# Expert lookup: two threshold comparisons as relus on ScalarE, and the applications in a row behind the search

### What does this kernel compute?

```python
q = (xn @ wq.T).reshape(B, N, 2, HEADS, DIM_KEY).transpose(2, 0, 1, 3, 4)
sim = jnp.einsum('pbnhd,hkpd->pbnhk', q, keys)
sx, ix = jax.lax.top_k(sim[0], TOPK)
sy, iy = jax.lax.top_k(sim[1], TOPK)
all_scores = (sx[..., :, None] + sy[..., None, :]).reshape(B, N, HEADS, TOPK * TOPK)
all_indices = (ix[..., :, None] * NUM_KEYS + iy[..., None, :]).reshape(B, N, HEADS, TOPK * TOPK)
scores, pk = jax.lax.top_k(all_scores, TOPK)
indices = jnp.take_along_axis(all_indices, pk, axis=-1)
wd = table_down[indices]
wu = table_up[indices]
h = jnp.einsum('bnd,bnhkd->bnhk', xn, wd)
h = jax.nn.gelu(h, approximate=False) * jax.nn.softmax(scores, axis=-1)
out = jnp.einsum('bnhk,bnhkd->bnd', h, wu)
```

### What was edited?

The compares of `pos16` with the run starts and of the offsets with the ranks leave VectorE. ScalarE computes `short = relu(start - number)` for each of 15 thresholds (128x128 each; the threshold is a bias per partition) and then `past = relu(1 - short)` over all of them at once. For whole numbers that is 1 where the number has reached the threshold and 0 otherwise; threshold 0 is a constant row of ones. The second comparison reads TensorE's sum in `ps_turn` directly, so that the cast into `off16` is gone. `past` has two buffers, one for each comparison, and the two threshold tables become 128x16.

VectorE now does the six applications 2 to 7 in a row behind the search. Behind them come the columns (three operations, with the three weight operations between), the first product, the rows and the second product. On ScalarE the widening of the key steps moves from ahead of the row and column copies to behind the exponential. On TensorE the sum of the offsets (16 products) moves from behind block 3 to behind block 7, ahead of the second product. The core of the diff:

```diff
-    pos16, off16 = t.sb("pos16", [P, P], F16), t.sb("off16", [P, P], F16)
+    pos16 = t.sb("pos16", [P, P], F16)
-    past = t.sb("past", [P, TOP, P], F16)
+    short, past = ([t.sb(f"{n}{side}", [P, TOP, P], F16) for side in range(2)] for n in ("short", "past"))
...
                     pick(i - 2, 3, 4)
-                if keys:
-                    wait(pe, c_past, i, 1)
-                    wait(pe, c_tt, i - 1, 1)
-                    for a in range(TOP):
-                        last = mm(ps_t[:, 3, :], m.scaled[:, a, :], past[:, a, :] if a else pos16[:, :],
-                                  start=(a == 0), stop=(a == TOP - 1))
-                    last.then_inc(c_off.sem, 1)
                 if finish:
                     pick(i - 2, 4, 5)
                 if ahead:
                     sims(i + 1, 3, 4)
                 if finish:
                     pick(i - 2, 5, NP)
+                if keys:
+                    wait(pe, c_past, i, 1)
+                    wait(pe, c_over, i - 1, 1)
+                    wait(pe, c_tt, i - 1, 1)
+                    for a in range(TOP):
+                        last = mm(ps_t[:, 3, :], m.scaled[:, a, :], past[0][:, a, :] if a else pos16[:, :],
+                                  start=(a == 0), stop=(a == TOP - 1))
+                    last.then_inc(c_off.sem, 1)
+                if finish:
                     wait(pe, c_w, i - 2, NP)
                     wait(pe, c_oc, i - 3, 1)
                     if spread:
...
+
+            def compare(i, side, number, starts, c_missing, c_reached):
+
+                for a in range(1, TOP):
+                    last = nc.scalar.activation(short[side][:, a, :], number, ACT.Relu, scale=-1.0,
+                                                bias=starts[:, a:a + 1])
+                last.then_inc(c_missing.sem, 1)
+                wait(act, c_missing, i, 1)
+                nc.scalar.activation(past[side][:, 1:, :], short[side][:, 1:, :], ACT.Relu, scale=-1.0,
+                                     bias=1.0).then_inc(c_reached.sem, 1)
...
                     wait(act, c_val, i, 1)
                     nc.scalar.copy(key[:, :, 1:, :].rearrange("p s a h -> p s h a"),
                                    idx[:, :, :].rearrange("p (s h) a -> p s h a", s=2)).then_inc(c_key.sem, 1)
-                    wait(act, c_rise, i, 1)
-                    nc.scalar.copy(m.steps[:, :, :, :].rearrange("p s a (h k) -> p (s a h) k", k=TOP),
-                                   rise[:, :, :, :].rearrange("p s a h -> p (s a h)").unsqueeze(2).broadcast_to(
-                                       [P, 2 * TOP * PH, TOP])).then_inc(c_wide.sem, 1)
                 if spread:
                     wait(act, c_turn, i - 1, 1)
                     nc.scalar.copy(rowX[:, :, :], ps_t[:, 0, :].unsqueeze(2).broadcast_to([P, P, RL]))
...
                     nc.scalar.copy(wlX[:, :, :], ps_wl.unsqueeze(2).broadcast_to([P, P, JL])).then_inc(c_tc.sem, 1)
                 if keys:
+                    wait(act, c_pos, i, 1)
+                    compare(i, 0, pos16[:, :], m.first, c_short, c_past)
                     wait(act, c_below, i, 1)
                     nc.scalar.activation(e[:, :, :], e[:, :, :], ACT.Exp).then_inc(c_e.sem, 1)
+                    wait(act, c_rise, i, 1)
+                    nc.scalar.copy(m.steps[:, :, :, :].rearrange("p s a (h k) -> p (s a h) k", k=TOP),
+                                   rise[:, :, :, :].rearrange("p s a h -> p (s a h)").unsqueeze(2).broadcast_to(
+                                       [P, 2 * TOP * PH, TOP])).then_inc(c_wide.sem, 1)
+                    wait(act, c_off, i, 1)
+                    compare(i, 1, ps_t[:, 3, :], m.rank, c_less, c_over)
                 if ahead:
                     copy_sims(i + 1)
...
-            vec.wait_ge(zeroed, 1)
+            for side in range(2):
+                v.memset(past[side][:, 0, :], 1.0).then_inc(zeroed, 1)
+            vec.wait_ge(zeroed, 3)
-            def weigh(i, between):
-
-                wait(vec, c_e, i, 1)
-                ch.start(v.tensor_reduce(den[:, :], e[:, :, :], AXX, ALU.add))
-                between(FILLED + 1)
-                ch.wait()
-                ch.start(v.reciprocal(den[:, :], den[:, :]))
-                between(FILLED + 2)
-                ch.wait()
-                v.tensor_tensor(wgt[:, :].rearrange("p (n k) -> p n k", n=PH), e[:, :, :],
-                                den[:, :].unsqueeze(2).broadcast_to([P, PH, TOP]), ALU.mult).then_inc(c_dec.sem, 1)
+            def runs_product(i):
+
+                wait(vec, c_past, i, 1)
+                wait(vec, c_wide, i, 1)
+                wait(vec, c_turn, i - 1, 1)
+                v.tensor_tensor(prod[:, 0, :, :], past[0][:, :, :], m.steps[:, 0, :, :], ALU.mult)
+
+            def weigh(i, step):
+                if step == 0:
+                    wait(vec, c_e, i, 1)
+                    ch.start(v.tensor_reduce(den[:, :], e[:, :, :], AXX, ALU.add))
+                elif step == 1:
+                    ch.wait()
+                    ch.start(v.reciprocal(den[:, :], den[:, :]))
+                else:
+                    ch.wait()
+                    v.tensor_tensor(wgt[:, :].rearrange("p (n k) -> p n k", n=PH), e[:, :, :],
+                                    den[:, :].unsqueeze(2).broadcast_to([P, PH, TOP]), ALU.mult)
+
+            def ranks_product(i):
+                wait(vec, c_over, i, 1)
+                v.tensor_tensor(prod[:, 1, :, :], past[1][:, :, :], m.steps[:, 1, :, :], ALU.mult).then_inc(c_dec.sem, 1)
...
-                ch.link(v.tensor_copy(pos16[:, :].rearrange("p (h k) -> p h k", h=PH), pos[:, :, :]))
+                v.tensor_copy(pos16[:, :].rearrange("p (h k) -> p h k", h=PH), pos[:, :, :]).then_inc(c_pos.sem, 1)
-
-                v.tensor_tensor(past[:, :, :], pos16[:, :].unsqueeze(1).broadcast_to([P, TOP, P]),
-                                m.first[:, :, :], ALU.is_ge).then_inc(c_past.sem, 1)
-                wait(vec, c_past, i, 1)
-                wait(vec, c_wide, i, 1)
-                wait(vec, c_turn, i - 1, 1)
-                v.tensor_tensor(prod[:, 0, :, :], past[:, :, :], m.steps[:, 0, :, :], ALU.mult)
-                fill(2)
-                wait(vec, c_off, i, 1)
-                ch.link(v.tensor_copy(off16[:, :], ps_t[:, 3, :]))
-                ch.start(v.tensor_tensor(past[:, :, :], off16[:, :].unsqueeze(1).broadcast_to([P, TOP, P]),
-                                         m.rank[:, :, :], ALU.is_ge))
-                fill(3)
-                ch.wait()
-                v.tensor_tensor(prod[:, 1, :, :], past[:, :, :], m.steps[:, 1, :, :], ALU.mult)
+                for g in range(2, NP):
+                    fill(g)
...
-            def spread_out(i):
-                wait(vec, c_tc, i, 1)
-                wait(vec, c_p, i - 1, NP)
+            def columns(i, step):
-                ch.link(v.tensor_tensor(runs(0), over_runs(colX),
-                                        m.iota[:, 0:JJ].rearrange("p (g j) -> p g j", j=JL).unsqueeze(1).broadcast_to(
-                                            [P, P, JJ // JL, JL]), ALU.is_equal))
-                ch.link(v.tensor_tensor(runs(1), runs(0), over_runs(wlX), ALU.mult))
-                v.tensor_tensor(runs(0), runs(0), over_runs(whX), ALU.mult)
+                if step == 0:
+                    wait(vec, c_tc, i, 1)
+                    wait(vec, c_p, i - 1, NP)
+                    ch.start(v.tensor_tensor(
+                        runs(0), over_runs(colX),
+                        m.iota[:, 0:JJ].rearrange("p (g j) -> p g j", j=JL).unsqueeze(1).broadcast_to(
+                            [P, P, JJ // JL, JL]), ALU.is_equal))
+                elif step == 1:
+                    ch.wait()
+                    ch.start(v.tensor_tensor(runs(1), runs(0), over_runs(wlX), ALU.mult))
+                else:
+                    ch.wait()
+                    v.tensor_tensor(runs(0), runs(0), over_runs(whX), ALU.mult)
+
+            def rows(i):
...
-            WEIGH, FIND, SPREAD = 2, 12, 2
-            FILLED = 4
+            def last_part(i, keys, spread):
+                for step in range(3):
+                    if spread:
+                        columns(i - 1, step)
+                    if keys:
+                        weigh(i, step)
+                if keys:
+                    runs_product(i)
+                if spread:
+                    rows(i - 1)
+                if keys:
+                    ranks_product(i)
+
+            WEIGH, FIND, SPREAD = 2, 9, 2
...
-                    fill(FILLED)
-                    base = part(weigh, i, base, WEIGH, fill)
-                    fill(NP - 1)
-                if spread:
-                    part(spread_out, i - 1, base, SPREAD)
+                part(last_part, i, base, WEIGH * keys + SPREAD * spread, keys, spread)
...
-    m.first, m.rank = a.sb("first", [P, TOP, P], F16), a.sb("ranks", [P, TOP, P], F16)
```

(15 more changed lines are left out.)

### Where does the old version spend its time?

One profiled execution on the slowest core, in us unless ns is written; L12 is line 12 of the kernel. 1 busy time (PEld: TensorE's weight loads), 2 busy tenths in 40 slices (PEclk: granted clock), 3 DMA queues, 4 the chain that ended last, 5 costly groups with the idle time before them and its releaser, 6 DMA issues. The chain is left out here.

```text
span 4017.3 us, 91830 instructions
## 1 busy us (share of the span) xinstructions
PE 3661.8 (91%) x36043; PEld 2372.1 (59%) x36043; DVE 3287.4 (82%) x11039; ACT 2207.8 (55%) x2509; POOL 199.3 (5%) x294
## 2 busy tenths in 40 slices
PE   5899789999999999999999966999999999999989
PEld 4699743343433333333333345777777777777778
DVE  4277557888888888888888449999999999999994
ACT  2166443777778787878787813444444434444332
POOL 0311210000000000000000000000000000000000
PEclk8799886999999999999999988999999999999989
DMA  3699651010101010100100030000000000000000
GB/s 141 267 358 365 202 161 43 1 19 2 19 1 19 2 19 1 14 6 6 15 1 1 1 136 8 14 13 13 13 13 14 16 13 14 13 13 13 14 11 12
DMA packets 83224, 201.93 MB, mean 50 GB/s; under 512 B 13984, under 2 KB 55200, under 8 KB 69728
## 3 DMA queue, kind: packets, MB, share of 16 engines
q1 hardware_dynamic: 72944, 162.02, 12.9%
q0 software_dynamic: 8496, 27.15, 1.8%
q10 hardware_dynamic: 1536, 9.31, 0.6%
HBM read 148.42 MB, written 50.03 MB: 49 GB/s over the span
## 5 line engine op out<-in xcount | busy, mean ns | idle before, releaser
L1153 DVE TENSOR_REDUCE mxc<-sq 128x1 f32<-128x512 f32 (+3 forms) x2304 | 1397.9, 642 | 249.2 <-PE sq L1208 145.6
L1075 ACT ACTIVATE pT<-st,abias_pair 128x1024 f32<-128x1024 f32 (+1 forms) x1152 | 1223.9, 1067 | 345.1 <-PE st L1226 199.2
L1208 PE MATMUL sq<-ka,qa 54*128 54x512 f16 (+3 forms) x2304 | 828.0, 377 | 33.2 <-DVE mxc L1153 19.2
L1226 PE MATMUL st<-qa,ka 54*128 54x512 f16 (+1 forms) x2304 | 785.1, 374 | 21.7 <-ACT pT L1075 20.6
L1253 PE MATMUL o<-pT,vpair 128*32 128x256 f32 x8704 | 698.8, 393 | 3.3 <-ACT o_sb L1091 2.8
L1226 PEld LDWEIGHTS st<-qa,ka 54*128 54x128 f16 x2304 | 202.6, 93 | 583.0 <-issue 450.7
L1698 PE MATMUL ps_up<-arena,G 128*128 128x256 f32 x2048 | 476.1, 396 | 25.1 <-DVE G L1889 25.1
L1647 PE MATMUL ps_down<-xh_t,arena 128*128 128x128 f32 x4096 | 471.3, 276 | 5.6 <-ACT G L1725 5.6
L1647 PEld LDWEIGHTS ps_down<-xh_t,arena 128*128 128x128 f32 x4096 | 465.4, 192 | 14.2 <-ACT G L1725 11.5
L1698 PEld LDWEIGHTS ps_up<-arena,G 128*128 128x128 f32 x2048 | 404.5, 199 | 87.0 <-DVE G L1889 28.3
L1754 ACT ACT_TABLE_LOAD x32 | 41.1, 1283 | 509.9 <-PE ps_up L1698 509.9
(11 more groups left out here) (266 smaller groups left out, 4400.2 us busy)
## 6 DMA issues: line engine op xcount, KB each, us to landing
w<-in_w SPq DMA_DIRECT2D x78, 1024.0 KB, 8.5
xs<-sorted_x SPq DMA_DIRECT2D x39, 258.0 KB, 10.2
sorted_x<-blank SPq DMA_DIRECT2D x9, 1032.0 KB, 12.5
kq<-halves SPq DMA_DIRECT2D x8, 1024.0 KB, 6.0
ka<-kq SPq DMA_DIRECT2D x48, 128.0 KB
qa<-kq SPq DMA_DIRECT2D x48, 128.0 KB
rows<-in_x SPq DMA_DIRECT2D x4, 1024.0 KB, 9.1
arena<-rows SPq DMA_DIRECT2D x8, 512.0 KB, 10.1
```

The costliest lines, as they stand in the source:

```text
L1075: nc.scalar.activation(pT[s % 4][:, :, q0:], st[:, s % 2, :, q0:], ACT.Exp, bias=abias[u][:, hd, kt:kt + 1]).then_inc(c_exp.sem, 1)
L1153: nc.vector.tensor_reduce(mxc[b % 2][:, hd, a, k:k + 1], sq[:, n % 2, 0:w], AXX, ALU.max).then_inc(c_max.sem, 1)
L1208: last = mm(sq[:, n % 2, 0:w], m.qa[uu][used, q:q + P], m.ka[uu][used, k * QB:k * QB + w], start=True, stop=(k < b))
L1226: last = mm(st[:, s % 2, j, q0:], m.ka[u][used, kt * P:(kt + 1) * P], m.qa[u][used, b * QB + q0:(b + 1) * QB], start=True, stop=(r < 0))
```

### How fast was the old version?

| what | value |
|---|---|
| measured time, median | 4018.21 us |
| profiled execution, its own time | 4018.99 us |
| span of its profile | 4017.3 us |
| PE / DVE / ACT / POOL busy over the whole span | 91% / 82% / 55% / 5% |
| DVE share of the chain that ended last | 22% |
| PE share of the chain that ended last | 13% |

### Did it help?

Change in run time: +0.35%.

The changed kernel took 4032.26 us (median of six, 4026.77 to 4043.64) against 4018.12 us of the kernel before: ratio 1.0035, 95% interval 1.002 to 1.0049. In a later comparison the same kernel gave 1.0004, 0.9986 to 1.0022. It is not faster; it is level or up to half a per cent slower.

What follows compares the result with a forecast made beforehand. VectorE was taken to set the pace, about 50 us a lookup tile. About 0.5 us kept plus 0.4, less new links, gave 0.65 us over about 31 tiles, or 20 us: 3998 us, range 3976 to 4020.

Steps and rivals of the forecast that it cites:

- The step that failed: In the lookup, TensorE's second product can start two to three microseconds earlier relative to VectorE, worth 0.4 us a tile.
- the wait for the second-key sum: VectorE's wait for TensorE's sum of second keys, 7.9 us in 20 tiles, should vanish: 0.4 us a tile.
- The 3.0 us of comparisons and cast: Two comparisons and a cast taken from VectorE, 1.48 + 0.28 + 1.22 us a tile, all on the path.
- The waits in the row: VectorE's waits for TensorE's choice blocks in the six applications: about 0.35, 0.27, 1.35, 0.25 and 0.3 us, 2.5 in all.
- the 0.65 that were counted: Net gain per lookup tile in us: about 0.5 plus 0.4, minus a little for new links.
- The slower case that was named: Each block adds a 0.2 us hand-over, first comparison delays second product: 0.4 us lost a tile, 4030 us; chance of slower 0.17.
- the 6 that were estimated: ScalarE's first comparison, fifteen relus and a wide one, about 6 us, as long as the row of applications, should fit.

### Why was the prediction wrong?

The prediction was 3998 us, faster by 20; the change took 4032 us, and 4026 in another comparison.

**Main cause: the time that TensorE won became a wait, and the wait cost it its clock where VectorE depends on it.** The comparisons left VectorE, so TensorE could begin its second product 2.0 us earlier (31.8 us after the begin of the search in place of 33.8) and was done with the next tile's first product earlier. It then stood 3.6 us a tile before the high halves that VectorE gives in its search (0.9 us before the change). In that wait, or just behind it, the granted clock fell from 1.0 to 0.5, 2.4 to 1.2 GHz, and the 34 small products that turn the choice around, with those for the weights behind them, took about 4 us in place of 2.2. All blocks came later, and VectorE waited 3.1 us a tile in the row of six applications, which is what had been taken off it. The experiment that shows it adds work: with 14 products of no use in the wait, the clock at these products stays at 1.0 in all full tiles but the first, the row waits 1.9 us, the tile goes from 49.48 to 48.09 us, and the kernel takes 3997.2 us, 0.993 of the kernel before (0.9906 to 0.9954). The changed kernel without them took 1.0035 of it, and 1.0004 in another comparison. Within one execution of the changed kernel, without any added work, the five tiles in which the clock stayed at 1.0 took 48.0 us, and those in which all of these products ran at 0.5 took 49.7 to 49.9.

The Trainium skill says on the page "TensorE: Matmul & The Clock Gate", section "Part 1: The HAM clock gate", that "the default state is throttled, and activity releases the throttle", with two levels. The trace of the changed kernel agrees: its windows show 1.0 and 0.5, the fall comes while TensorE is idle in the tile shown (in about half of the tiles just behind the wait), and filling the wait with products of no use took the fall away. When a fall comes is less simple. A wait of 3.0 to 3.6 us left the clock at 1.0 in 5 of 29 tiles of one execution. In the tile shown of the kernel before, it fell at the begin of the second product behind 10 us in which TensorE was busy for 6.8 us and never idle for longer than 0.8 us at a time.

**The step that failed** was the one that let the second product start two to three microseconds earlier and counted 0.4 us a tile for it, because the wait for the second-key sum should vanish. The wait did vanish (7.9 to 0.7 us in 20 tiles). But an earlier TensorE was booked as pure gain, and the clock was in no term of the sum. VectorE paced the loop, so TensorE could only be early by waiting at the next thing that VectorE gives, and with the fall of the clock in it that wait had a price of about 1.4 us a tile (49.48 - 48.09).

The 0.4 us themselves were a price of the clock. In the kernel before, VectorE waited for the second-key sum only in tiles that follow a second product slowed by a fall: 0.4 to 0.7 us, twice 2.0, and 0.03 in the others. The changed kernel's second product took 14.03 us in every full tile, and the fall had moved to where it costs more.

**What the sum had right.** The 3.0 us of comparisons and cast did lie on the path. The waits in the row were put at 2.5 us; they measured 3.1 with the falls and 1.9 at full clock. With the extra products the tile is 49.30 - 48.09 = 1.2 us shorter than in the kernel before, more than the 0.65 that were counted. Not all of that is the change: the kernel before had falls as well, and its tiles without their price took 49.0 us. Against these the tiles of 48.0 us are 1.0 us shorter, and that is what the change is worth where the clock holds on both sides. The kernel before with extra products was not run.

**What was missing from the sum.** The step that fills the pipeline. The prediction multiplied the gain of a full tile by 31. In the first step of the lookup nothing stands beside the comparisons: no applications, no columns, no rows. There VectorE waited 6.59 + 2.72 + 4.40 us for ScalarE, and the step went from 29.7 to 39.7 us; the second one lost 1.8 us more. With VectorE making the comparisons in the first two steps alone, the first step took 31.0 us, and the kernel 4017.0 us, 0.9982 of the kernel before. That the kernel with the extra products lands on the forecast 3998 us is luck: its full tiles won 35 us in place of 19, and its first two steps lost 12 that were not counted.

**The slower case that was named** (a hand-over of 0.2 us a block, and the first comparison holding up the second product, 4030 us) has the right time by luck, for another reason. ScalarE's first comparison took 4.50 us for fifteen relus and 1.80 for the wide one, 6.3 in all against the 6 that were estimated. TensorE waited 0.76 us a tile for it, but VectorE did not: in 20 tiles it waited 1.2 us for ScalarE's exponential and no more.

What stays open is why the clock falls in one tile and not in the next, and how much of the spread of these times comes from it. The kernel before scattered as well, in one comparison from 4010 to 4032 us with mean granted clocks of 0.948 to 0.955. With the extra products the clock stood at 0.962 to 0.963 and five runs lay within 5.5 us; with the first two steps mended as well it was 0.958 to 0.963, and four runs lay 13 us apart.

### What carries over to other kernels?

When work leaves the engine that sets the pace, ask where the engines around it will stand idle afterwards, and what they do right behind that wait: if it is short work that the pacing engine needs, a fall of TensorE's clock there is dear (1.4 us a tile here), while a fall in the long second product of the kernel before cost some 0.3 us a tile (49.30 against 49.0). Look at the granted clock by windows of one or two microseconds over one tile, not at its mean: 0.955 and 0.944 hide that the fall moved from the second product to the products that everything waits for. And count the first and last steps of a pipeline by themselves, for work that is hidden in a full step is bare in them.

### What did the runs show of the hardware?

- Fourteen 128x512 products whose result nobody reads, 3.19 us a tile, brought the changed kernel to 0.993 of the kernel before, from 1.0004 and 1.0035 without them (3997.2 us against 4025.9 and 4032.3, in three comparisons).
- Before the same wait of TensorE, 3.0 to 3.6 us, the same code kept its granted clock of 1.0 in 5 of 29 tiles of one execution; in the other tiles, most with a wait as long, it fell to 0.5.
- At half clock sixteen 128x128 products took 1.91 us and at full clock 1.06.
- In the kernel before, the second product took 14.08 us where the clock held, 15.77 in a tile where it began at half, and 17.14 at the longest.
- ScalarE's relu of 128x128 came every 0.30 us (4.50 us for fifteen, f16 from SBUF) and every 0.26 us from PSUM (3.97 us), though the profile gives 399 and 408 ns for one: they overlap.
